# Decoder layer on one core: the setup rewritten, and the steady order of self-attention changed

**Profile.** The page is one execution under the profiler, slowest core; times in us unless marked ns, Lnnn a source line. Parts: engine busy times, 40 slices in busy tenths (PEclk is TensorE's granted clock), DMA queues, the critical chain, the costliest instruction groups (busy, mean ns, idle before and its releaser), DMA issues.

```text
span 874.7 us, 18391 instructions
## 1 busy us (share of the span) xinstructions
PE 769.5 (88%) x5662; PEld 687.3 (79%) x5693; DVE 524.0 (60%) x1187; ACT 453.0 (52%) x1600; POOL 370.5 (42%) x364
## 2 busy tenths in 40 slices
PE   3996799999999669999998898999999999987188
PEld 3585688878788558888888797998999999986177
DVE  6245687787787347899996554555455545541056
ACT  2132588888788458776775452434343433432043
POOL 4001244434444235577775690289716600006700
PEclk9577899999999779999999999999999999998579
DMA  5604112221221100000132242156623311112311
GB/s 162 169 1 144 49 52 94 96 85 62 97 96 61 49 7 2 13 24 24 36 121 53 88 145 67 36 169 218 191 84 121 115 42 42 37 36 86 107 45 59
DMA packets 47645, 69.65 MB, mean 80 GB/s; under 512 B 5006, under 2 KB 39334, under 8 KB 47590
## 3 DMA queue, kind: packets, MB, share of 16 engines
q1 hardware_dynamic: 37413, 39.71, 13.9%
q0 software_dynamic: 8576, 29.10, 10.2%
q10 hardware_dynamic: 1600, 0.15, 0.1%
HBM read 40.76 MB, written 28.18 MB: 79 GB/s over the span
## 4 chain that ended last, share of the span: by engine, by line
PE 50%; DVE 17%; issue 11%; ACT 11%; DMA 1%; POOL 0%; DVEq 0%; ACTq 0%; SPq 0%
PE PQ L260 11%; PE PQ L262 11%; PE PQ L261 11%; ACT prob L1132 4%; PE PQ L1019 4%; ACT prob L1194 3%; DVE ptl L1295 2%; PE PQ L957 2%; PE PQ L956 2%; PE PQ L955 2%; DVE negm L1402 2%; PE PQ L789 2%; PE PQ L777 1%; PE PQ L807 1%; DVE negm L1515 1%
## 5 line engine op out<-in xcount | busy, mean ns | idle before, releaser
L260 PE MATMUL PQ<-wts,hth 128*128 128x256 f32 x424 | 124.0, 293 | 5.5 <-DVE htl L1295 5.1
L262 PE MATMUL PQ<-wts,htl 128*128 128x256 f32 x424 | 119.5, 282 | 0.0
L261 PE MATMUL PQ<-wts,hth 128*128 128x256 f32 x424 | 119.2, 281 | 0.0
L1132 ACT ACTIVATE prob<-PQ,negm 128x128 f32<-128x128 f32 x256 | 90.5, 368 | 22.7 <-DVE negm L1402 22.2
L1194 ACT ACTIVATE prob<-PQ,negm 128x77 f32<-128x77 f32 x256 | 79.3, 347 | 40.0 <-DVE negm L1515 40.0
L1062 ACT ACTIVATE hth<-PQ 128x512 fp32r<-128x512 f32 x106 | 58.5, 598 | 76.8 <-PE PQ L1019 76.8
L1295 DVE TENSOR_TENSOR htl<-PQ,hth 128x512 fp32r<-128x512 f32 x106 | 68.8, 687 | 45.7 <-ACT hth L1062 45.6
L260 PEld LDWEIGHTS PQ<-wts,hth 128*128 128x128 f32 x424 | 80.4, 190 | 7.7 <-issue 4.4
L261 PEld LDWEIGHTS PQ<-wts,hth 128*128 128x128 f32 x424 | 80.9, 191 | 0.0
L262 PEld LDWEIGHTS PQ<-wts,htl 128*128 128x128 f32 x424 | 80.5, 190 | 0.0
L1265 ACT ACTIVATE hact<-PQ 128x512 f32<-128x512 f32 x74 | 44.4, 599 | 68.0 <-DVE PQ L1678 63.3
(11 more groups left out here) (237 smaller groups left out, 2343.9 us busy)
## 6 DMA issues: line engine op xcount, KB each, us to landing
slots<-zeros SPq DMA_DIRECT2D x16, 1024.0 KB, 4.3
raw<-in_L_ffn_exp_w_dram POOLq DMA_DIRECT2D x16, 1024.0 KB, 6.0
xf_sb<-slots SPq DMA_DIRECT2D x39, 128.0 KB, 2.0
slots<-y_sb SPq DMA_DIRECT2D x37, 128.0 KB, 1.7
b_all<-in_L_ffn_exp_b_dram POOLq DMA_DIRECT2D x6, 512.0 KB, 4.3
X<-in_x_dram SPq DMA_DIRECT2D x1, 2048.0 KB, 18.1
raw<-in_L_ffn_shared_w_dram SPq DMA_DIRECT2D x2, 1024.0 KB, 6.8
out_dram<-X SPq DMA_DIRECT2D x16, 128.0 KB, 1.7
```

The costliest lines, as they stand in the source:

```text
L260: pe.matmul(o, lh, rh, start=start, stop=False)
L261: pe.matmul(o, lh, rl, start=False, stop=False)
L262: return pe.matmul(o, ll, rh, start=False, stop=stop)
L1132: last = nc.scalar.activation(prob[s][:, j, :], self_s[:, s % 2, j * P:(j + 1) * P], ACT.Exp, bias=negm[:, q, u:u + 1], accum_out=den[:, q ...
```

**Starting point.**

- median of 3 runs: 876.61 us (864.32 to 877.24)
- profiled execution, own time: 876.51 us
- its span: 874.7 us
- TensorE matmul busy: 769.5 us, 88%
- VectorE busy: 524.0 us, 60%
- ScalarE busy: 453.0 us, 52%
- GpSimd busy: 370.5 us, 42%
- mean granted TensorE clock: 0.938

**Task.**

```python
x = x + attn(layernorm(x))          # 16 heads of 16, each query sees the last 64 keys (63 initial keys and values given)
x = x + xattn(layernorm(x), ctx)    # 16 heads of 64, 77 keys from ctx (2, 77, 192), bias on the output
x = x + ffn(layernorm(x))           # shared MLP 256-1024-256 plus top 2 of 8 experts of the same size
# attn: softmax(q k_window^T / 4) v_window @ Wo.T, with q, k, v = x @ Wq.T, x @ Wk.T, x @ Wv.T
```

**Patch.** Setup: the loads of `ctx` and of the cross-attention weights no longer wait for the fills of GpSimd, and the first two tiles of `x` are loaded apart from the rest. The identity is made first, and TensorE waits for it alone. The padded output weights (`wo_pad`, `WOh`, `WOl`) are gone; the fourth weight is transposed with the other three. The 192 context channels are split in 96 and 96 instead of 128 and 64. The first layer norms run between the query chunks, and of the six chunks of value products (`value_products`) one comes ahead of the first tile and five inside tile 0's call; the value buffer is split over two places to make room.

Steady order: values are projected later and into the free half of the bank of the output projection (`self_v`); the two heads that share rows of `self_o` are put apart by column half, and one masked scaling on ScalarE and one masked multiply-add on VectorE join them into `whole`, which GpSimd splits into `oth` and `otl`. The output projection then has two terms. `xth` and `xtl` have two buffers. On VectorE the maxima of quad 1 come before the low part of the keys, and the layer norm and the maxima of quad 3 before the residual addition.

```diff
     def _(sp):
-        sp.wait_ge(made_steps, 11)
-        sp.dma_start(lastk[1:W, :, :], last_k).then_inc(ld["last"], 16)
         sp.dma_start(ctx_sb[:, :, :], ctx.rearrange("b k d -> k b d")).then_inc(ld["ctx"], 16)
...
+        sp.dma_start(X[:, 0:2, :], xf[:, 0:2, :]).then_inc(ld["x"], 16)
         sp.dma_start(xo_sb[:, :, :], xo.rearrange("(c p) n -> p c n", p=P)).then_inc(ld["xo"], 16)
-        sp.dma_start(X[:, :, :], xf).then_inc(ld["x"], 16)
+        sp.dma_start(X[:, 2:NT, :], xf[:, 2:NT, :]).then_inc(ld["x2"], 16)
...
     def self_attention(i, par, on, starts=0):      # GpSimd
             if on[1]:
                 normalize(0)
+            if on[2]:
+                pool.wait_ge(a["of"], C + i - 1)
+                pool.wait_ge(a["op"], C + i - 2)
+                pass_waits(pool)
+                pool.tensor_copy(oth[:, :, :, :], whole[:, :, :, :]).then_inc(a["oh"], 1)
+                pool.wait_ge(a["oh"], C + i - 1)
+                pass_waits(pool)
+                pool.tensor_tensor(otl[:, :, :, :], whole[:, :, :, :], oth[:, :, :, :].bitcast(F32), ALU.subtract).then_inc(a["ol"], 1)
+            if on[1]:
+                normalize(1)
...
     def _(pe):
-        pe.wait_ge(made_steps, 14)
+        pe.wait_ge(ident_made, 2)
...
     def self_attention(i, par, on, starts=0):      # TensorE
             if on[0]:
                 pe.wait_ge(a["kB"], C + i)
-                projected(self_qkv[:, 1, 0:D], 1)
-                projected(self_qkv[:, 1, D:2 * D], 2).then_inc(a["kv"], 1)
+                projected(self_qkv[:, 1, 0:D], 1, par).then_inc(a["k"], 1)
+            if filling:
+                value_products(1)
...
             transposed(0)
             scores(2)
             if on[0]:
+                pe.wait_ge(a["x1"], C + i - 2)
+                projected(self_v, 2, par).then_inc(a["vq"], 1)
                 pe.wait_ge(a["lq"], C + i + 1)
...
                 stacked(qs, 0, a["qT"])
                 pe.wait_ge(a["lk"], C + i + 1)
-                pe.wait_ge(a["v"], C + i + 1)
                 stacked(qs, 1, a["qT"])
+            if filling:
+                pe.wait_ge(a["v"], C + 1)
+                value_products(2)
+                value_products(3)
             if on[2]:
-                pe.wait_ge(a["oh"], C + i - 1)
                 pe.wait_ge(a["ol"], C + i - 1)
+                if on[0]:
+                    pe.wait_ge(a["v"], C + i + 1)
                 pe.wait_ge(a["x1"], C + i - 2)
-                for g in range(2):
-                    for e in range(2):
-                        last = split_product(pe, self_m, (oth[:, 2 * g + e, :, :].rearrange("p b n -> p (b n)"), otl[:, 2 * g + e, :, :].rearrange("p b n -> p (b n)")),
-                                             (WOh[:, 2 * g + e, :], WOl[:, 2 * g + e, :]), g + e == 0, g + e == 2)
+                for g in range(DC):
+                    last = split_product(pe, self_m, [m[:, g, :, :].rearrange("p b n -> p (b n)") for m in (oth, otl)],
+                                         (WTh[:, g, 3 * D:4 * D], WTl[:, g, 3 * D:4 * D]), g == 0, g == 1)
                 last.then_inc(a["op"], 1)
...
+            if on[2]:                               # ScalarE
+                act.wait_ge(a["pv"], C + (i - 1) * 4)
+                act.wait_ge(a["of"], C + i - 2)
+                nc.scalar.activation(of0[:, :, :, :].rearrange("p g b n -> p (g b) n"), self_o.rearrange("p (c e n) -> p e c n", c=4, e=2)[:, 0, :, :],
+                                     ACT.Copy, scale=owner[:, 0:1]).then_inc(a["of0"], 1)
...
+            peaks(1)                                # VectorE
+            if on[0]:
                 dve.wait_ge(a["hk"], C + i + 1)
                 less_high(ks[:, :, 16:32], self_qkv[:, 1, 0:D].rearrange("p (h d) -> p h d", h=H), ks[:, :, 0:16]).then_inc(a["lk"], 1)
+            if on[2]:
+                dve.wait_ge(a["of0"], C + i - 1)
+                dve.wait_ge(a["ol"], C + i - 2)
+                dve.scalar_tensor_tensor(whole[:, :, :, :].rearrange("p g b n -> p (g b) n"), self_o.rearrange("p (c e n) -> p e c n", c=4, e=2)[:, 1, :, :],
+                                         owner[:, 1:2], of0[:, :, :, :].rearrange("p g b n -> p (g b) n"), ALU.mult, ALU.add).then_inc(a["of"], 1)
...
             inverse_sums(2)
+            if on[4]:
+                ln_steps[2](i + 2)
+            peaks(3)
             if on[2]:
                 dve.wait_ge(a["op"], C + i - 1)
                 xt = tile_of(i - 2)
                 dve.tensor_tensor(xt, self_m, xt, ALU.add).then_inc(a["x1"], 1)
-            if on[4]:
-                ln_steps[2](i + 2)
-            peaks(3)
```

More of the change, by code:

```diff
@@ L74, in decoder_layer @@
     CK, CD = ctx.shape[1:]
+    CH = CD // 2
     XA = xq.shape[1]
@@ L150, in decoder_layer @@
     ks = reg.place("ks", [P, H, 64], F32)
-    r3b = reg.at
     xn = reg.place("xn", [P, D], F32)
-    xth = reg.place("xth", [P, DC, P], F32R)
-    xtl = reg.place("xtl", [P, DC, P], F32R)
+    xth = [reg.place(f"xth{i}", [P, DC, P], F32R) for i in range(2)]
+    xtl = [reg.place(f"xtl{i}", [P, DC, P], F32R) for i in range(2)]
     stats = reg.place("stats", [P, 16], F32)
@@ L159, in decoder_layer, with values_of @@
     K = idle.place("K", [P, PAIRS, 4, HB], F32R)
+    VZ = P + 2 * CK + P
+    VB_LOW = 2
+    VB = [idle.place("VBa", [P, VB_LOW, B, VZ], F32)]
+    def values_of(p):
+        return (VB[0], p) if p < VB_LOW else (VB[1], p - VB_LOW)
     V0 = [reg.place(f"V0_{i}", [P, D], F32) for i in range(2)]
@@ L268, in pass_waits @@
         eng.sem_inc(passed, 1)
-    ld = {n: sem("ld_" + n) for n in ("x", "w4", "ctx", "last", "lastv", "xq", "xk", "xv", "xo",
+    ld = {n: sem("ld_" + n) for n in ("x", "x2", "w4", "ctx", "last", "lastv", "xq", "xk", "xv", "xo",
                                       "small", "biases")}
     made = sem("made")
+    ident_made, last_made = sem("ident_made"), sem("last_made")
     made_steps = sem("made_steps")
@@ L310, in decoder_layer, with chunks_gone, chunks_gone_from @@
     block = block_ctx.__enter__()
-    CH_WT, CH_WO, CH_CT, CH_KI, CH_WQ, CH_K, CH_V, CH_A, CH_VW = 0, 2, 3, 4, 5, 7, 9, 11, 19
-    CHUNKS = 25
+    CH_WT, CH_CT, CH_WQ, CH_KI, CH_K, CH_V, CH_A, CH_VW = 0, 2, 3, 5, 6, 8, 10, 18
+    CHUNKS = 24
+    BANK_OF = [n % 4 for n in range(CH_VW)] + [1 + n % 3 for n in range(CHUNKS - CH_VW)]
+    def chunks_gone(n):
+        return max([m + 1 for m in range(n) if BANK_OF[m] == BANK_OF[n]], default=0)
+    def chunks_gone_from(bank):
+        return max(m + 1 for m in range(CHUNKS) if BANK_OF[m] == bank)
     HALF = FL // 2
@@ L421, in _ @@
     def _(pool):
+        pool.memset(ident[:, :], 0.0).then_inc(ident_made, 1)
+        pool.wait_ge(ident_made, 1)
+        pool.affine_select(out=ident[:, :], in_=ident[:, :], compare_op=ALU.not_equal, fill=1.0,
+                           base=0, pattern=[[-1, P]], channel_multiplier=1).then_inc(ident_made, 1)
+        pool.memset(lastk[:, :, :], 0.0).then_inc(last_made, 1)
+        pool.memset(vinit[:, :], 0.0).then_inc(last_made, 1)
+        pool.memset(ks[:, :, :], 0.0).then_inc(last_made, 1)
         for s in credited:
             pool.sem_inc(s, C)
+        pool.wait_ge(ks_hi, 1)
+        pool.tensor_copy(ks[0:W, :, 32:48], ks[0:W, :, 0:16]).then_inc(ks_dup, 1)
         steps = 0
@@ L439, in _ @@
         did(pool.memset(qs[:, :, :], 0.0))
[L440 to L443, removed]
+        did(pool.memset(rows16[:, :], 1.0))
+        did(pool.memset(zeros[:, :], 0.0))
         pool.wait_ge(made_steps, steps)
-        for m in (ident, identb):
-            did(pool.affine_select(out=m[:, :], in_=m[:, :], compare_op=ALU.not_equal, fill=1.0,
-                                   base=0, pattern=[[-1, P]], channel_multiplier=1))
+        did(pool.affine_select(out=identb[:, :], in_=identb[:, :], compare_op=ALU.not_equal, fill=1.0,
+                               base=0, pattern=[[-1, P]], channel_multiplier=1))
         did(pool.affine_select(out=before[:, :], in_=before[:, :], compare_op=ALU.is_gt, fill=0.0,
@@ L463, in _, with inverse_deviation @@
         pool.wait_ge(made_steps, steps)
-        pool.wait_ge(ks_hi, 1)
-        pool.tensor_copy(ks[0:W, :, 32:48], ks[0:W, :, 0:16]).then_inc(ks_dup, 1)
+        pool.affine_select(out=rows16[:, :], in_=rows16[:, :], compare_op=ALU.is_ge, fill=0.0, base=0,
+                           pattern=[[-32, 4]], channel_multiplier=1).then_inc(rows_made, 1)
+        pool.wait_ge(rows_made, 1)
+        pool.affine_select(out=rows16[:, :], in_=rows16[:, :], compare_op=ALU.is_ge, fill=0.0, base=15,
+                           pattern=[[32, 4]], channel_multiplier=-1).then_inc(rows_made, 1)
+        def inverse_deviation(st, s, t):
+            pool.wait_ge(s, C + t * 4 + 3)
+            pool.tensor_tensor(st[:, 8:9], st[:, 7:8], minus_half[:, :], ALU.pow).then_inc(s, 1)
         pool.wait_ge(ld["lastv"], 16)
+        pool.wait_ge(ks_dup, 1)
         pool.sem_inc(made, 1)
-        pool.wait_ge(p_pe, CHUNKS)
```

(143 more changed lines are left out.)

143 lines of the change are left out of this document (67 added, 76 removed).

**Predicted.** The prediction took TensorE to bound the steady loop, and waits and the clock the setup. From 876.6 us it took 22 for the setup and 12 for the loop, giving 842 us, range 827 to 857.

**Effect.** New time over old: 0.9647, so faster.

The changed kernel takes 836.47 us (833.22 to 843.65, 10 runs) against 877.46 us (864.09 to 882.07, 10 runs): 41 us or 4.7% less by the medians. The ratio of 0.9647, or 3.5%, with a 95% interval of 0.9589 to 0.9704, leaves the longest runs out.

What follows compares the result with a forecast made beforehand.

Steps and rivals of the forecast that it cites:

- the setup: Work ahead of the steady loop: earlier loads, norm beside query products and value products as filling save 19 to 25 us, taken as 22.
- the loop: Steady loop of self-attention: a tile at 12.4 us, so 15 tiles save about 12 us.
- a stretch of 24 us at the low clock: Setup: 24 us run at a granted clock of 0.50, counted into the 8 to 9 us from earlier loads.
- Loads at once, key products 8 to 9 us earlier: Setup: with loads issued at once, key products start near 15 us instead of 23.8, half-clock stretch included.
- Value products as filling: First two tiles: value products (14.8 us) fill 4 to 6 idle us of TensorE and partly hold up the clock.
- The norm beside the query products: Setup: the norm runs beside the query products, so the 7 idle us of TensorE from 74 to 82 us vanish.
- The halved output projection, 0.7 us a turn: Steady loop: four groups of three products become two; six fewer at 0.118 us save about 0.7 us a tile.
- The forecast turn of 12.4 us: Steady loop: one tile was to take 12.4 us, against 13.18 us before.
- TensorE is the limit: Steady loop: TensorE is busy for 12.07 of a tile's 13.18 us, against 10.97 of VectorE and 10.96 of ScalarE.
- the wait for the key eviction: Steady loop: this wait, 3.2 us in 11 times, should shrink as the residual addition moves behind the last maxima.
- The way to the other side: Longer chain to the output projection holds TensorE about 1.5 us a tile; saving under 15 us, time near 863 us.
- the smaller output split: Steady loop, VectorE: a 0.69 us subtraction is given up for a 0.43 us one.

**Why the prediction was right, and which of its terms were not.**

The forecast was 842 us with a range of 827 to 857; the kernel took 836.5 against 877.5. The direction and the size hold, but two terms were mis-sized, against each other, so that the nearness of the sum is partly luck: the setup gave 34 us instead of 22, the loop 8 instead of 12.

**The main cause was one that I had not named.** The largest part of the gain is that the 192 context channels are contracted as 96 and 96 rows instead of 128 and 64. I had counted a stretch of 24 us at the low clock into a gain that earlier loads should bring. But the key products start only 4 us earlier (19.8 us against 23.8), and with those loads issued late again the kernel still took 836.4 us. With nothing but the even split put into the kernel before, it took 858.35 us instead of 876.0: 17.7 of the 41 us by the medians, and 18.9 us at the first finished tile in the traces; against the few runs of the kernel before near 864 us it is only some 6. Two costs of the uneven form make it up. First, at the full clock its 64 matmul instructions took 14.6 us against 8.5 in the even form: the weight loader is idle for 0.16 us ahead of each product where it is never idle in the even form, and two instructions take 0.46 us instead of 0.26. It seems to be the change of rows that costs, and not the 64 rows: eight transposes of 64 rows behind each other load their weights without such a gap (0.70 us in all). Products of this width with 64 rows throughout were not tried. The Trainium skill, page "TensorEngine Tiling (Array Packing)", section "Key Properties", says that changing the tiling mode drains TensorE; that agrees with this, if a product of 64 rows counts as another mode than one of 128, while 96 and 96 are one; no run here shows that it does.

Second, the granted clock: it was 0.50 (1.2 GHz) from 26 to 52 us in the kernel before, so that two instructions took 0.81 us. It had fallen after TensorE stood still near 22 to 23.7 us, and came back only some 5 us after the uneven products had given way to the query products. In the changed kernel it fell as well, after a wait of 2.64 us, and with late loads after a stop of most of 4 us, but both times it was back when the even products began. The uneven form does not bring the clock down by itself: put back into the changed kernel, with no stop just before it, it ran at the full clock in the profiled run (841.0 us), while two other runs took 854.5 and 860.7 us. That the low clock made these two long, and that it is what separates the runs of the kernel before near 864 us from those near 877, fits by size and was not traced. Nor is it shown why TensorE stays at the low clock through the uneven products.

**Loads at once, key products 8 to 9 us earlier: mis-sized.** The key products started 4 us earlier in the trace, and undoing the early loads alone cost no time that the medians show. What was missing is that loads issued early also take longer to land: those of the query weights of cross-attention were issued at 3.3 us instead of 13.6, 10.3 earlier, but landed after 12.3 us instead of 6.3. The DMA engines were busy throughout from 8 us on (a share of 1.07 from 8 to 14 us, against 0.05 before), so it looks as if the loads hold each other up. The transposes of these weights then took 3.5 us instead of 2.0, most of them at a clock of 0.50. TensorE's own start came 4.3 us earlier (9.3 us instead of 13.6), since it no longer waits for GpSimd's fills; what it waited for last was the load of the attention weights.

**Value products as filling: right in direction, not settled in size.** I took 4 to 6 idle us of the first two tiles, and some clock. With all of them ahead of the first tile the kernel took 842.35 us, 5.9 more, but its trace had lost 2.8 us before the place of the edit, and by the traces the filling is worth 1 to 4 us. It does not keep the clock up by itself: in the changed kernel the clock stayed full after a wait of 2.60 us in the first tiles, while with the same filling and the same wait it fell to 0.50 for about 7 us in the traces with late loads and with the uneven split put back. **The norm beside the query products: right by the traces.** Before, TensorE idled for 5.8 us for the first normalized tile; after, it waited 1.8 us there. It was not tried alone.

**The halved output projection, 0.7 us a turn: right as a price, wrong as a gain.** Done twice over, it lengthened the turn from 12.31 to 13.02 us, by just this. But the turn had come down only from 12.73 to 12.31. The forecast turn of 12.4 us was nearly met; the 12 us of saving were too many because they were counted from a turn of 13.18 us, the longest of the fifteen.

What failed besides is the step "TensorE is the limit": it is the limit in one part of the turn. In the other, from the first scores to the transposes of the first quad, the chain of scores, maxima, exponentials and GpSimd's work ends 5.10 us behind the start of the turn in both traces. TensorE reached that point after 5.52 us before and after 5.23 now. That part of the turn held 0.71 us of value projection before and holds none now, yet this is not what won the 0.29 us: with the value projection put back there TensorE still reaches the point after 5.23 us. All but gone in both cases is a wait of 0.41 us for ScalarE's copy of the transposed probabilities (`pt`), which ScalarE took behind `ks` and `xth` and now takes ahead of them (it waited 4.5 us in 11 turns before, 0.6 in 11 turns in either kernel since). That order was not tried alone. In the rest of the turn the value projection (0.77 us) stands where the halved projection freed 0.72, and the 0.12 us that this part is shorter is the wait for the key eviction, which was 3.2 us over 11 turns and has gone but for one of 0.5 us, as I had forecast. So the six products saved paid for the value projection's new place, and the 0.4 us a turn came from two waits of TensorE. A wait of 0.64 us for GpSimd's first normalization stays. These lines of the timeline after, with the turn starting at 108.39 us, show it:

```profile
108.39 0.39 PE L799 MATMUL PQ<-window,identb 128*128 128x512 bf16 x1
...
111.89 0.62 ACT L1104 ACTIVATE pt<-PQ 128x512 f32<-128x512 f32 x1
111.93 0.55 POOL L489 TENSOR_TENSOR stats<-stats,minus_half 128x1 f32<-128x1 f32 x1 [0.26 <-POOL V L523]
...
112.37 0.63 ACT L1104 ACTIVATE ks<-PQ 128x512 fp32r<-128x512 f32 x1
112.45 1.04 POOL L507 TENSOR_TENSOR prob<-prob,rden 128x512 f32<-128x512 f32 x1
...
113.62 0.65 PE L818 MATMUL PQ<-ident,prob 128*128 128x128 f32 x4 [0.64 <-POOL prob L507]
```

and these of before, with the turn starting at 132.05 us, where TensorE comes to the same point with nothing from GpSimd to wait for, but with a wait for ScalarE just ahead of it:

```profile
132.05 0.39 PE L773 MATMUL PQ<-window,identb 128*128 128x512 bf16 x1 [0.25 <-DVE K L1466]
...
135.80 0.60 ACT L1062 ACTIVATE ks<-PQ 128x512 fp32r<-128x512 f32 x1
...
136.11 1.04 POOL L486 TENSOR_TENSOR prob<-prob,rden 128x512 f32<-128x512 f32 x1
136.30 0.38 ACT L1062 ACTIVATE xth<-PQ 128x256 fp32r<-128x256 f32 x1
...
136.56 0.60 ACT L1062 ACTIVATE pt<-PQ 128x512 f32<-128x512 f32 x1
...
137.22 0.42 PE L807 MATMUL PQ<-pt,V 128*32 128x128 f32 x8 [0.41 <-ACT pt L1062]
137.57 0.66 PE L789 MATMUL PQ<-ident,prob 128*128 128x128 f32 x4
```

Moving the value projection back to cover the wait for GpSimd made the kernel 3.6 us slower (840.06 us) and the turn 0.3 us longer, because TensorE then had to wait for the low parts of the next input and of the output, 1.04 us a turn from start to start in place of the 0.77 us of value projection.

**The way to the other side** that I had named, a longer chain to the output projection that holds TensorE, was through ScalarE, VectorE and twice GpSimd. It opened no wait of TensorE in the changed kernel, but only because the value projection was moved ahead of it; with that moved back, TensorE waited for its last step in each of 11 turns.

**What stays open.** Of the 41 us, 17.7 are the even split, about 8 the loop and 1 to 6 the filling. The other 9 to 14 (the early norm, the padded output weights that are gone from the setup, TensorE's earlier start, the clock in the first tiles) were not taken apart.

**What to carry to other kernels.**

Contract 192 rows as 96 and 96, not as 128 and 64, and look for such a pair wherever a stretch of small products runs at a steady pace with an idle weight loader: the pace of two instructions (0.46 against 0.26 us here) shows it whatever the clock does. A busy share of 92% (12.07 us of a turn of 13.18) does not make an engine the limit of the whole turn. Lay off the turn from one landmark and see which engine sets each part, since work moved out of a part that another engine's chain closes brings TensorE only as far as the end of that chain. Take the turn from many, not from one. And a wait seen in a trace may stand in the cheapest place: before it is covered, ask what then comes late.

**What the runs showed that I had not expected.**

The normalization of a tile on VectorE (`xn`, 128x256, SBUF to SBUF) took 0.90 us in all 12 turns read before and 0.38 us in all 11 after, with the same operands. Before, it began while GpSimd multiplied its probabilities, and after, it begins ahead of GpSimd, whose multiplication then takes 1.12 us instead of 1.04. The same holds inside the kernel before: at 104.25 us, ahead of GpSimd's operation at 104.41, it took 0.38 us too. Both engines, before:

```profile
142.45 0.90 DVE L1373 TENSOR_SCALAR xn<-X,stats 128x256 f32 x1
142.15 1.04 POOL L486 TENSOR_TENSOR prob<-prob,rden 128x512 f32<-128x512 f32 x1 [1.04 <-DVE rden L1411]
```

and after:

```profile
118.19 0.38 DVE L1424 TENSOR_SCALAR xn<-X,stats 128x256 f32 x1
118.35 1.12 POOL L507 TENSOR_TENSOR prob<-prob,rden 128x512 f32<-128x512 f32 x1 [0.74 <-DVE rden L1470]
```

0.9 us is about what is left of GpSimd's operation from where VectorE's began (0.74 us) and a little, so it looks as if one waits for the other. The Trainium skill, page "GPSIMD Engine Reference", section "1. Specifications", says that GpSimd shares its SBUF interfaces with VectorE, with contention for some kinds of VectorE instruction; these rows agree, though no run shows that this one is of those kinds. The reordering on VectorE thus took 0.5 us a turn off it, besides the 0.2 us of the smaller output split that I had counted. What these 0.5 us are worth to the turn was not tried.
